# A recurrent stage with its sums over head channels as two-part float32r products, its cuts on GpSimd, and the experts' last cut on ScalarE

## The edit

In the recurrent stage:

- The five sums are products of 512 columns in float32r, two each, summed in PSUM: ones times `upper`, and ones times `lower`. ScalarE writes `upper`, a float32r copy of the squares (for n, q and y the square taken again, for k and b a copy); GpSimd writes `lower`, the squares less `upper`. One pair of tiles serves all five sums in turn.
- The sum for y goes from the tail to `back`, behind all eight pairs of the next tile (`group_squares`, with the roots on ScalarE in `group_roots`). The sum for k goes from ahead of the first chunk to behind that chunk's u. The products `vst` go behind the second chunk's product for u.
- GpSimd cuts q and k into their bfloat16 parts, and makes `invT`'s base in four slices. The base of `inv` is one VectorE operation per half, since its mask is now in `amask`.
- ScalarE copies `v_st` and `gT`. The statistics of the next x go to the end of `front`. The mix for g goes out in halves; that for w goes behind the first zz.
- The wait for the last `invT` goes from the head of the first chunk to its fifth group.

In the experts' stage ScalarE makes the high part of xf (`keep_high`), and `cut_xf`, now one subtraction, stands ahead of `shift_logits`.

The diff, cut to what is spoken of:

```diff
+        upper, lower = sb("upper", FM, F32R), sb("lower", FM, F32R)
...
+                def block_sums(name, parts, of):
                     free(name)
-                    for h in range(2):
-                        last = mm(ps[:, job_no[name] % F, COLS * h:COLS * h + COLS], ones, src[:, h, :], start=True, stop=True)
+                    pe.wait_ge(s_lower.sem, s_lower.at(t, square_no[parts]))
+                    for i, part in enumerate((upper, lower)):
+                        last = mm(bank(name), ones[of][:, :], part[:, :, :].rearrange("p h c -> p (h c)"), start=(i == 0), stop=(i == 1))
...
-                pe.wait_ge(s_mix.sem, s_mix.at(t, 1))
-                project("g1", two(w_in["g1"]), two(mixed["g"]))
+                for h in range(HALVES):
+                    pe.wait_ge(s_mix.sem, s_mix.at(t, h + 1))
+                    last = mm(bank("g1", wide=COLS), w_in["g1"][:, h, :], mixed["g"][:, h, :], start=(h == 0), stop=(h == HALVES - 1))
...
+            def group_squares(t):
+                pe.wait_ge(s_ylower.sem, s_ylower.at(t, 1))
+                for i, part in enumerate((upper, lower)):
+                    last = mm(ps[:, 7, :], ones["ones64"][:, :], part[:, :, :].rearrange("p h c -> p (h c)"), start=(i == 0), stop=(i == 1))
...
                     if p == 3:
                         give_way()
                 give_way()
+                if t:
+                    group_squares(t - 1)
...
-                pe.wait_ge(s_invsb.sem, s_invsb.at(t, LEVELS - 1))
...
+                    if c == 0:
+                        pe.wait_ge(s_invsb.sem, s_invsb.at(t, LEVELS - 1))
                     into(6, prod(5), vv, True)
...
+        @block.gpsimd
+            def transposed_base(t):
+                n = PAIRS // 4
+                for i in range(4):
+                    p = slice(n * i, n * i + n)
+                    pool.wait_ge(s_amsb.sem, s_amsb.at(t, n * i + n))
+                    if i == 3:
+                        pool.wait_ge(s_first.sem, s_first.at(t, 2))
+                    gp.tensor_tensor(invT[:, p, :], am[:, p, 0, :], const("low0t").unsqueeze(1).to_broadcast([128, n, 64]),
+                                     ALU.mult).then_inc(base_step.sem, 1)
+                    pool.wait_ge(base_step.sem, base_step.at(t, i + 1))
+                    gp.tensor_tensor(invT[:, p, :], invT[:, p, :], const("eye64").unsqueeze(1).to_broadcast([128, n, 64]),
+                                     ALU.add).then_inc(s_base.sem, 1)
+            def cut_square(n, t, high_done, low_done):
+                pool.wait_ge(*high_done)
+                gp.tensor_tensor(lower[:, :, :], squares[n][:, :, :], upper[:, :, :], ALU.subtract).then_inc(low_done, 1)
+            def front(t):
+                for n in FRONT_SQUARES:
+                    if n == "b":
+                        cut_parts(t, "q")
+                    cut_square(n, t, (s_upper.sem, s_upper.at(t, square_no[n])), s_lower.sem)
+                cut_parts(t, "k")
...
-                f(sq[:, :, :], kk[:, :, :], ACT.Square).then_inc(s_sq.sem, 1)
+                f(sq[:, :, :], kk[:, :, :], ACT.Square)
+                f(upper[:, :, :], kk[:, :, :], ACT.Square).then_inc(s_upper.sem, 1)
                 nc.scalar.preload_act_table_set(LOG_SET)
...
                 mix("g")
+                yield 2
                 mix("w")
-                yield 2
...
-                    ve.tensor_tensor(inv[:, p, :], am[:, p, 6, :], wide("low0", n=n), ALU.mult)
-                    ve.tensor_tensor(invT[:, p, :], am[:, p, 0, :], wide("low0t", n=n), ALU.mult
-                                     ).then_inc(back_step.sem, back_step.up())
-                    dve.wait_ge(back_step.sem, back_step.at(t))
-                    ve.tensor_tensor(inv[:, p, :], inv[:, p, :], wide("eye64", n=n), ALU.add).then_inc(s_first.sem, s_first.up())
-                    ve.tensor_tensor(invT[:, p, :], invT[:, p, :], wide("eye64", n=n), ALU.add
-                                     ).then_inc(s_base.sem, s_base.up())
+                    ve.tensor_tensor(inv[:, p, :], am[:, p, 6, :], wide("eye64", n=n), ALU.add).then_inc(s_first.sem, s_first.up())
...
+            def keep_high(t):
+                act.wait_ge(s_hid.sem, s_hid.at(t, len(BLOCKS)))
+                act.wait_ge(s_xf.sem, s_xf.at(t, 1))
+                act.sem_inc(s_passed, 1)
+                f(hi["xf"][:, :, :], xf[:, :, :], ACT.Copy).then_inc(s_xfhi.sem, 1)
...
-                ve.tensor_copy(hi["xf"][:, :, :], xf[:, :, :]).then_inc(dve_step.sem, dve_step.up())
-                dve.wait_ge(dve_step.sem, dve_step.at(t))
+                dve.wait_ge(s_xfhi.sem, s_xfhi.at(t, 0))
                 ve.tensor_tensor(lo["xf"][:, :, :], xf[:, :, :], hi["xf"][:, :, :], ALU.subtract).then_inc(s_xhi.sem, 1)
...
                         if more and name == "e1_w2":
+                            cut_xf(t)
                             shift_logits(t)
-                            cut_xf(t)
```

More of the change, by code:

```diff
@@ L474, in back @@
                     give_way()
-                pe.wait_ge(s_vst.sem, s_vst.at(t, 0))
-                pe.wait_ge(s_invsb.sem, s_invsb.at(t, LEVELS - 1))
+                pe.wait_ge(took["A"].sem, took["A"].at(t, taken["vst"][1], back=1))
                 for c in range(NCH):
@@ L529, in tail @@
                 yield 0
-                pe.wait_ge(s_ysq.sem, s_ysq.at(t, 1))
-                for h in range(2):
-                    last = mm(ps[:, 7, COLS * h:COLS * h + COLS], ones64, ysq[:, h, :], start=True, stop=True)
-                last.then_inc(s_gvar.sem, s_gvar.up())
+                if t == NT - 1:
+                    group_squares(t)
                 for k in range(1, 6):
@@ L624, in front @@
                     ready("a" + n)
-                    f(hsq[n][:, :, :], halves(bank("a" + n)), ACT.Square).then_inc(s_hsq.sem, 1)
+                    f(hsq[n][:, :, :], halves(bank("a" + n)), ACT.Square)
+                    if n == "q":
+                        f(upper[:, :, :], halves(bank("aq")), ACT.Square).then_inc(s_upper.sem, 1)
+                    if t is not FIRST:
+                        act.wait_ge(s_cut.sem, s_cut.at(t, i + 1, back=1))
                     f(raw[n][:, :, :], halves(bank("a" + n)), ACT.Copy).then_inc(took["A"].sem, took["A"].up())
@@ L644, in front @@
                 f(hsq["k"][:, :, :], hsq["k"][:, :, :], ACT.Exp, scale=-0.5).then_inc(s_rqk.sem, 1)
-                for k in range(12, 18):
+                act.wait_ge(s_rk.sem, s_rk.at(t, 1))
+                f(upper[:, :, :], rk[:, :, :], ACT.Copy).then_inc(s_upper.sem, 1)
+                for k in range(14, 18):
                     yield k
@@ L654, in front @@
                 last.then_inc(s_feat.sem, 1)
+                ready("vst")
+                f(v_st[:, :, :, :].rearrange("p a g d -> p (a g d)"), bank("vst"), ACT.Copy
+                  ).then_inc(took["A"].sem, took["A"].up())
+                ready("g2")
+                f(gT[:, :, :], halves(bank("g2")), ACT.Copy).then_inc(took["A"].sem, took["A"].up())
                 yield 18
@@ L729, in mix @@
                                                        xn_all[:, h, :, bass.ds((t + 1) * TT + 1, TT)], ALU.mult, ALU.add)
[L730 to L741 removed]
+                        last.then_inc(s_mix.sem, s_mix.up())
+                if t is FIRST:
+                    statistics(t)
                 yield 0
@@ L823, in front @@
                 for i, n in enumerate("qk"):
-                    hi, mid, lo = (part[n][:, k, :, :] for k in range(3))
                     dve.wait_ge(s_rqk.sem, s_rqk.at(t, i + 1))
@@ L850, in front @@
                     ve.tensor_copy(p_end[:, c, :, :], ends[:, c, :, :, CH - 1])
-                ready("vst")
-                ve.tensor_copy(v_st[:, :, :, :].rearrange("p a g d -> p (a g d)"), bank("vst")
-                               ).then_inc(took["V"].sem, took["V"].up())
-                dve.sem_inc(s_vst.sem, 1)
-                ready("g2")
-                ve.tensor_copy(gT[:, :, :], halves(bank("g2"))).then_inc(took["V"].sem, took["V"].up())
+                if t < NT - 2:
+                    statistics(t + 1)
                 ready("b")
```

168 lines of the change are left out of this document (102 added, 66 removed).

## The program it belongs to

```python
kk = kk / jnp.maximum(jnp.linalg.norm(kk, axis=-1, keepdims=True), 1e-12)      # per head of 64 channels
S = S * dt[:, :, None, :] + sa[..., None] * (kkt * at)[:, :, None, :] + vt[..., None] * kt[:, :, None, :]
y = jnp.einsum('bhvk,bhk->bhv', S, rt)                                         # one step per token
y = (y - mean) / jnp.sqrt(var + EPS) * ln_w.reshape(H, HD) + ln_b.reshape(H, HD)
y = y + jnp.sum(r4 * k4 * r_k, axis=-1, keepdims=True) * v4
q = _rms(heads(wq), qn_w)                                                      # per head of 16 channels
k = _rms(heads(wk), kn_w)
xf = _rms(x, n2_w).reshape(-1, C)
logits = jnp.nan_to_num(xf @ gate_w.T)
o2 = _gelu(_gelu(_gelu(xf @ e2_l1.T) @ e2_l2.T) @ e2_l3.T) @ e2_l4.T           # one of four experts
```

## Baseline

| | us |
|---|---|
| median of 3 runs | 2550.2 (2545.1 to 2552.4) |
| the profiled execution | 2549.8 |
| its span in the profile | 2548.1 |
| TensorE busy | 2361.6 (93%) |
| VectorE busy | 1925.7 (76%) |
| ScalarE busy | 1282.8 (50%) |
| GpSimd busy | 222.1 (9%) |

### One profiled run, no edit

One profiled execution on the slowest core, in us unless ns is written; L12 is line 12 of the kernel. 1 busy time (PEld: TensorE's weight loads), 2 busy tenths in 40 slices (PEclk: granted clock), 3 DMA queues, 4 the chain that ended last, 5 costly groups with the idle time before them and its releaser, 6 DMA issues. The chain is left out here.

```text
span 2548.1 us, 68575 instructions
## 1 busy us (share of the span) xinstructions
PE 2361.6 (93%) x27552; PEld 1697.3 (67%) x27552; DVE 1925.7 (76%) x3888; ACT 1282.8 (50%) x1940; POOL 222.1 (9%) x376
## 2 busy tenths in 40 slices
PE   5999999999999995899999999999999999999998
PEld 4777777777777775233333334333359999999998
DVE  6778777878878783698888888889846665756665
ACT  3333343343333331256666676676665555555554
POOL 0000000000000000221011111110351000000000
PEclk9999999999999998599999999999999999999999
DMA  2000010000001100122011111120121101010100
GB/s 81 15 23 23 23 31 23 23 23 23 23 23 27 26 23 19 47 69 67 26 47 49 35 54 37 36 63 6 61 82 34 35 27 38 24 40 22 41 21 29
DMA packets 144242, 90.24 MB, mean 35 GB/s; under 512 B 74688, under 2 KB 136768, under 8 KB 143872
## 3 DMA queue, kind: packets, MB, share of 16 engines
q1 hardware_dynamic: 141008, 79.92, 11.1%
q0 software_dynamic: 1840, 6.03, 0.7%
q10 hardware_dynamic: 1152, 0.79, 0.1%
HBM read 57.02 MB, written 29.36 MB: 34 GB/s over the span
## 5 line engine op out<-in xcount | busy, mean ns | idle before, releaser
L1407 DVE TENSOR_REDUCE a_mx<-ps 128x1 f32<-128x512 f32 (+3 forms) x1152 | 689.1, 655 | 110.6 <-PE ps L1240 56.4
L1383 ACT ACTIVATE a_pt<-ps 128x1024 f32<-128x1024 f32 (+3 forms) x640 | 539.9, 896 | 313.7 <-PE ps L1258 313.3
L1279 PE MATMUL ps<-a_pt,a_v_st 128*32 128x512 f32 (+3 forms) x2560 | 304.8, 548 | 1.1 <-POOL a_pt L1193 1.0
L2018 DVE TENSOR_TENSOR e_h_lo<-v_all,e_h_hi 128x512 fp32r<-128x512 f32 x208 | 146.9, 707 | 182.9 <-ACT e_h_hi L1865 180.0
L1258 PE MATMUL ps<-arena 64*128 64x512 bf16 (+7 forms) x1280 | 198.8, 355 | 18.3 <-ACT a_pt L1383 9.7
L1235 PE MATMUL ps<-arena 64*128 64x512 bf16 (+3 forms) x640 | 199.1, 369 | 16.7 <-DMA arena<-q_scratch 11.0
L1258 PE MATMUL ps<-a_qa,a_ka 64*128 64x512 bf16 (+7 forms) x1280 | 186.6, 349 | 15.9 <-ACT a_pt L1383 10.1
L1863 ACT ACTIVATE v_all<-ps 128x512 f32<-128x512 f32 x176 | 105.3, 598 | 176.8 <-PE ps L1736 174.8
L1235 PE MATMUL ps<-a_ka,a_qa 64*128 64x512 bf16 (+3 forms) x640 | 186.2, 350 | 2.4 <-DVE a_mx L1407 1.1
L1235 PEld LDWEIGHTS ps<-arena 64*128 64x128 bf16 x640 | 58.6, 96 | 161.0 <-DVE a_mx L1407 129.3
L1193 POOL TENSOR_SCALAR_AFFINE_SELECT a_pt<-a_pt 128x256 f32<-128x256 f32 x256 | 103.2, 409 | 695.3 <-ACT a_pt L1383 693.0
(11 more groups left out here) (333 smaller groups left out, 5494.5 us busy)
## 6 DMA issues: line engine op xcount, KB each, us to landing
v_all<-o_scratch SPq DMA_DIRECT2D x256, 32.0 KB
o_scratch<-a_o_sb SPq DMA_DIRECT2D x31, 256.0 KB, 2.5
q_scratch<-r_q_part SPq DMA_DIRECT2D x192, 32.0 KB, 1.5
k_scratch<-r_k_part SPq DMA_DIRECT2D x192, 32.0 KB, 1.5
a_ka<-k_scratch SPq DMA_DIRECT2D x192, 32.0 KB, 1.8
a_qa<-q_scratch SPq DMA_DIRECT2D x192, 32.0 KB, 1.8
arena<-k_scratch SPq DMA_DIRECT2D x180, 32.0 KB, 1.8
arena<-q_scratch SPq DMA_DIRECT2D x180, 32.0 KB, 1.8
```

Source lines behind the costliest of these rows:

```text
L1279: last = mm(po[32 * h:32 * h + 32, off:512], v_st[b][:, j, h, :], pt[h // 2][g % 2][:, h % 2, off:512], start=(j == 0), stop=(j == 4 * qc ...
L1383: nc.scalar.activation(pt[x][g % 2][:, :, off:512], sc[x][:, :, off:512], ACT.Exp).then_inc(s_p[x], 1)
L1407: ve.tensor_reduce(mx[:, place_of(h0):place_of(h0) + heads, qt, kc], pm[:, k % RING, 0:heads * width].rearrange("p (h w) -> p h w", h=head ...
L2018: ve.tensor_tensor(lo[dst][:, o:o + 2, :], tmp[m % 2][:, :, :], hi[dst][:, o:o + 2, :], ALU.subtract).then_inc(s_lo.sem, s_lo.up())
```

## Forecast, written ahead of the run

The prediction took TensorE's order, with gaps, to bound the kernel (busy 93% of the span). Recurrent turns, 2.8 us times 15 (42), and 12.5 in the experts make 54.5 off 2549.8: 2495, range 2461 to 2534.

## On the chip

Change in run time: -3.4%.

| | before | after |
|---|---|---|
| median, us | 2550.9 (2545.1 to 2552.4, 4 runs) | 2463.7 (2459.4 to 2467.6, 4 runs) |
| ratio | | 0.966 (0.964 to 0.969) |
| the profiled execution; its span | 2549.8; 2548.1 | 2467.6; 2465.9 |

What follows compares the result with a forecast made beforehand.

Steps and rivals of the forecast that it cites:

- A: Recurrent turn, first product to first zz's product, with the mix for w moved behind: 2.0 us gained (0.4 to 3.3).
- D: Recurrent turn's two chunks, from the last zz product to the next turn: 1.45 us gained (0.4 to 1.85).
- the experts: Experts' stage: TensorE's wait for `cut_xf` goes, 12.5 us gained in all (11.5 to 13.8).
- B: The n sum in the recurrent turn: shorter, but ScalarE squares twice ahead of the roots; -0.1 us (-0.6 to 0.5).
- C: The q sum before the last zz: GpSimd's subtraction for q falls on `bT`; -0.55 us a turn (-1.2 to 0.1).
- rival 1: GpSimd doesn't get in VectorE's way, in the recurrent turn: 75 us gained there, 2461 in all; chance 0.15.
- half of it taken: At `bT`, GpSimd's subtraction for q could cost VectorE 0 to 1.28 us; half was charged.
- D's first term: From the last zz product to the first chunk, the k sum leaves the path: 1.04 us a turn gained.
- The front ahead of turn 0: Longer latency of three sums there, against a shorter base and fewer VectorE operations; with the last turn nothing, 3 either way.
- Rival 2: GpSimd and VectorE meet at most places: only 0.3 us a turn gained, turns of 59, 2534 in all; chance 0.17.
- Rival 3: The b sum, ahead of the next turn's products, waits for GpSimd's queue: slower, 2566; chance 0.06.
- Rival 4: The sums don't get cheaper, float32r products of 512 columns costing as float32: 0.7 us a turn lost, 2506; chance 0.03.

## Review

### Why the forecast was right in direction and too small

The forecast was 2495 (2461 to 2534) for 2463.7. The places were right: the gain is where A, D and the experts were expected, B and C give nothing or a little less, the wait for `inv` is small (0.21), those for u (but for the last turn) and `cut_xf` are gone, and the turn, with a mean of 55.84, ended below the 56 to 57 named for it. The size was not: the time lies below the 2475 to 2515 that the prediction gave to its own mechanism. It is in the range because the range reached down to the 2461 of rival 1, whose mechanism isn't what happened, and that is luck. Of 27.7 us that are missing in the sum, these are the parts: 17 in the 15 turns, 6 for the clock, 2.5 in the last turn, 2 in the experts and 0.5 in the first turn and ahead of it.

**The meetings with GpSimd, too dear.** The prediction charged 0.5 for the bases, 0.6 for dx and the mixes, 0.64 for `bT` and 0.4 for the state, 2.14 a turn. The rows show 0.47 and 0.43 for the bases (0.42 alone, nothing), 0.96 for dx and 0.96 for g (0.27 and 0.08 over 0.69 and 0.88), 0.83 for `bT` (0.41) and 0.42 for the first state (nothing): 0.8. One that I didn't count, `xn_tok` at 1.08 for 0.73, adds 0.35, ahead of the masks. So the step "half of it taken" was wrong in size, not in kind: VectorE does stand (1.50 for 0.41 where GpSimd was kept busy). The Trainium skill's rule ("GPSIMD Engine Reference", Key points) that GpSimd contends with VectorE instructions of two SBUF inputs agrees with it. But what a meeting costs is settled by tenths of a microsecond: in the change the state began 0.14 ahead of the cast's end and lost nothing, and it lost 0.44 when the two starts moved by 0.44 against each other. Half of each possible meeting was no estimate of that; the starts in the trace, put side by side in the new order, would have been a better one. The larger meetings (k's scaling, 2.67) fell where nobody waits, as the run with small cuts shows. The 0.2 for the mix for w behind zz came out as nothing as well (31.20, and 31.18 with w ahead). Together with the term below this is most of 15 times 1.1, 17 us.

**The gaps, too cheap.** D's first term was 1.04 and is 1.18 (its second, 0.2, came out as nothing: 3.59 for 3.58). At the experts I counted 0.77 to 0.92 of a seam and it gave 0.96, with the refill 1.03 a turn, 14.5 instead of 12.5. With `vst` put back the loss was 0.74 for a wait of 0.55. Each time the end of the last product ahead of a wait went with it.

**The clock, not seen.** I read one turn, and it was one of the four at 1.00. The fall in nine of the other ten was a part of what the wait for `inv` cost. 0.43 a turn, 6 us, is the net of this, 0.64, and of the stalls that both kernels have at other places. Here the runs show that waits in that place lower the clock and that with the long ones gone it stays up; before's own pair of waits was not rebuilt exactly, and why the same pair lowers it in some turns and not in others stays open. The Trainium skill ("TensorE: Matmul & The Clock Gate", The HAM clock gate) says that TensorE's clock is set by how busy TensorE has been of late. These rows agree: the clock fell at waits of 1.48, 1.82 and 2.82.

**The last turn and the front.** The front ahead of turn 0 came out at 0.5, where nothing was taken; it is the net of 6.7 lost ahead of turn 0 and 7.2 gained in it beyond a turn's 3.9, much larger terms than the 3 either way that were named, and that they cancel is luck. The last turn gained 2.5, since it has A's part of the gain too (z starts 2.0 earlier in it), which I had set against its longer latency.

**The rivals.** The time lies at rival 1's 2461, but its mechanism isn't what happened: GpSimd does get in VectorE's way, on the path by 1.2 a turn and beside it by more. Rival 2's turn of 59 isn't there. Rival 3's wait of the b sum for GpSimd is not among the waits. Rival 4 falls with the float32 run. Of the five sums the prediction gave n and q nothing, and that held; k's is worth 0.40 a turn, y's between nothing and 0.2.

### What to carry to other kernels

Take the mean of a loop's turns from the starts before you walk one of them, and look at the granted clock of each: a wait that lowers it costs more than its row, and a walk through a quick turn doesn't show it. A wait taken away gives back the end of the last product ahead of it as well, here 0.2. Work for a second engine on the same memory is cheap where the first has idle time behind it; before putting it there, lay the starts of the two side by side, since a shift of 0.44 turned a place that cost nothing into a wait of 0.58.
